# Attention and FFN block on one core: another order of the first query heads, of the weight splits and of the last scores

### What is the reference?

```python
xn = _layernorm(x, axis=-1)
q = (xn @ Wq.T) ; q = q * cos + _rotate_half(q) * sin
k_r = rotate(xn @ Wkr.T)                 # 32 of 64 frequencies of each key head
c_kv = xn @ Wdk.T ; k_c = c_kv @ Wupk.T ; v = c_kv @ Wupv.T
k = repeat(merge(k_r, k_c), 4) ; v = repeat(v, 4)
attn = softmax(where(causal, q @ k.T * scale, -1e9))
x = x + (attn @ v) @ Wo.T + (silu(xn @ Wg.T) * (xn @ Wu.T)) @ Wd.T
```

### What was edited?

In the opening, unit 0's last scores stand ahead of query head 5's projection. In the host's model the pieces of query heads 0 to 3 go before everything else that is ready. Query head 5 is rotated in buffers of its own (`spare_turn`), and VectorE waits there no longer for head 4's split. ScalarE evaluates one exponential on one column as the heads begin. In the last four steps scores stand at 0.7 of their former place, and in the last step with tiles W stands first. In chunk 0 of the first stage the weight splits of ScalarE and VectorE stand at other places: two ahead of the first transposed group, the others between the rotations.

```diff
--- before.py
+++ after.py
@@ -105,7 +105,7 @@
 PLACES = (("S", 0, 0.0), ("W", 0, 0.15), ("S", 1, 0.2), ("S", 2, 0.3), ("S", 3, 0.7), ("Q", 0, 1.0))
 LAG = 3
 OPENING = [("Q", 0, 0), ("Q", 1, 0), ("Q", 2, 0), ("S", 0, 0), ("Q", 3, 0), ("S", 0, 1), ("Q", 4, 0),
-           ("S", 0, 2), ("Q", 5, 0), ("S", 0, 3)]
+           ("S", 0, 2), ("S", 0, 3), ("Q", 5, 0)]
 
 
 def product_order(units):
@@ -127,8 +127,10 @@
                 continue
             if 0 <= n < units:
                 at = place * len(tiles) if k >= EARLY else 0.0
+                if kind == "S" and k >= UNITS - AHEAD:
+                    at *= 0.7
                 if kind == "W":
-                    at = min(at, first_pv + 0.4)
+                    at = min(at, first_pv + 0.4) if k < units else 0.0
                 step.append((at, 2 if at >= len(tiles) else 0, order, (kind, n, j)))
                 if kind == "Q" and blocks in (2, 3, 4):
                     step.append((len(tiles) - 0.6, 0, order, ("QF", n, j)))
@@ -147,6 +149,11 @@
 
 
 URGENT = {"T": 0, "PV": 0, "W": 0, "NORM": 0, "INV": 1, "QL": 1, "EXP": 2, "S": 2, "Q": 3}
+
+
+def rank(kind, n):
+
+    return -1 if kind in ("Q", "QL") and n < AHEAD else URGENT[kind]
 
 
 def followers(kind, n, j):
@@ -210,7 +217,7 @@
     while calendar:
         now, _, what, item = calendar.pop(0)
         if what == "ready":
-            ready[item[0][0]].append((URGENT[item[0][1]], now, next(serial), item))
+            ready[item[0][0]].append((rank(*item[0][1:3]), now, next(serial), item))
         elif what == "free":
             busy[item] = False
         elif what == "done":
@@ -296,6 +303,7 @@
         prob = [sb("short_prob", 23 * KB, [P, GRP, SHORT]), sb("long_prob", 35 * KB, [P, GRP, S])]
         acc = sb("acc", 51 * KB, [P, TB, D])
         late_qT = sb("late_qT", 67 * KB, [P, GRP, 2, 512], F32R)
+        spare_turn = sb("spare_turn", 79 * KB, [P, 2, 512])
 
         wkr = sb("wkr", 83 * KB, [P, 2, KC, 512], F32R)
         x_in = sb("x_in", 99 * KB, [P, CT, D])
@@ -468,6 +476,8 @@
 
             if 0 < n < AHEAD:
                 return prob[1][:, n, 0:512], prob[1][:, n, 512:1024]
+            if n == AHEAD + 1:
+                return spare_turn[:, 0], spare_turn[:, 1]
             return q_cos[:], q_sin[:]
 
         def early_x(sp):
@@ -680,12 +690,14 @@
             def chunk(c):
                 for n in range(G_XT, GROUPS):
                     if c == 0:
-                        if n < G_CT:
-                            split_weights(pieces[n:n + 1], w_hi)
+                        if n == G_XT:
+                            split_weights(pieces[0:3], w_hi)
+                        elif n == G_XT + 2:
+                            split_weights(pieces[3:4], w_hi)
                         elif n in (G_CT, G_CT + 1):
                             split_weights(key_pieces[n - G_CT:n - G_CT + 1], wk_hi)
-                        elif n in (G_KR, G_KR + 1):
-                            split_weights(pieces[KC + n - G_KR:KC + n - G_KR + 1], w_hi)
+                        elif n == G_KR:
+                            split_weights(pieces[KC:], w_hi)
                     if n == G_CT + 2 and c:
                         store_ff(c - 1)
                     if n == G_V:
@@ -800,19 +812,21 @@
 
             def projections(c):
                 for n in range(G_XT, GROUPS):
-                    if c == 0 and n in (G_KR, G_KR + 1):
-                        split_weights((KC + n - G_KR,))
+                    if c == 0 and n == G_XT:
+                        split_weights((0, 1))
                     elif c and n == G_CT:
                         finish_ffn(c - 1)
                     if G_KR <= n < G_KN:
                         turn_keys(c, n - G_KR)
+                        if c == 0 and n in (G_KR, G_KR + 2):
+                            split_weights((KC + (n - G_KR) // 2,))
                         if n > G_KR:
                             keys_lo(c, n - G_KR - 1)
                         continue
                     dst = xT[:, :, n - G_XT] if n < G_CT else cT[:, :, n - G_CT] if n < G_KR else stage[:, n % RING]
                     split_lo(c, n, dst[:, HI], dst[:, LO])
-                    if c == 0 and n < G_CT:
-                        split_weights((n - G_XT,))
+                    if c == 0 and n in (G_XT + 1, G_XT + 2):
+                        split_weights((n - G_XT + 1,))
                     if n == G_KN:
                         keys_lo(c, TURNS - 1)
                     if n >= G_V and c + 1 < CHUNKS:
@@ -1000,6 +1014,7 @@
                         .then_inc(q_split, 1)
 
         def heads_scalar(act):
+            nc.scalar.activation(rsum[:, 0:1], power[:, 0:1], ACT.Exp)
             for kind, n, j in ORDERS["act"]:
                 if kind == "EXP":
                     hd, W = n * GRP + j, key_blocks(n) * P
@@ -1052,8 +1067,10 @@
                     x = n // AHEAD % 2 * CHUNK
                     cos, sin = (qtab[:, i, x:x + CHUNK] for i in range(2))
                     dve.wait_ge(q_done, n + 1)
-                    if n >= AHEAD:
-                        dve.wait_ge(q_split, 1 if n == AHEAD else n)
+                    if n >= AHEAD + EARLY:
+                        dve.wait_ge(q_split, n)
+                    elif n == AHEAD:
+                        dve.wait_ge(q_split, 1)
                     elif n == 1:
                         dve.wait_ge(xT_stored, 16 * CHUNKS)
                     bank = query_bank(n)
```

### Where does the old version spend its time?

One profiled execution on the slowest core, in us unless ns is written; L12 is line 12 of the kernel. 1 busy time (PEld: TensorE's weight loads), 2 busy tenths in 40 slices (PEclk: granted clock), 3 DMA queues, 4 the chain that ended last, 5 costly groups with the idle time before them and its releaser, 6 DMA issues.

```text
span 2360.0 us, 33501 instructions
## 1 busy us (share of the span) xinstructions
PE 2318.7 (98%) x11776; PEld 1962.5 (83%) x11776; DVE 1485.3 (63%) x3630; ACT 1133.7 (48%) x2219; POOL 950.6 (40%) x803
## 2 busy tenths in 40 slices
PE   7999999998999999999999999999999999999998
PEld 6888888876888888888888888888888888888887
DVE  5453444435667676767676666667666767676765
ACT  3534535254445454545454544455444545454544
POOL 3000010103445454545454554545454545454542
PEclk9999999999999999999999999999999999999999
DMA  6766777798131313130312243321313131313010
GB/s 241 260 247 210 279 231 265 263 317 288 36 107 37 108 45 108 36 117 31 114 53 99 81 161 91 106 98 46 107 41 111 37 108 36 117 46 107 27 54 19
DMA packets 107814, 288.43 MB, mean 122 GB/s; under 512 B 8832, under 2 KB 41600, under 8 KB 96640
## 3 DMA queue, kind: packets, MB, share of 16 engines
q1 hardware_dynamic: 105536, 282.10, 35.1%
q10 hardware_dynamic: 2112, 4.19, 0.5%
HBM read 202.38 MB, written 83.89 MB: 121 GB/s over the span
## 4 chain that ended last, share of the span: by engine, by line
PE 86%; DMA 4%; DVE 4%; issue 3%; ACT 2%; POOL 1%; DVEq 0%; POOLq 0%; ACTq 0%; SPq 0%
PE ob L1153 16%; PE scores L1127 16%; PE qb L1107 14%; PE ob L1168 13%; PE ptb L1139 10%; PE ring L875 6%; PE ring L892 6%; DMA ff_raw<-in_ffw 3%; PE down L901 3%; PE ring L927 2%; DVE pT L1067 1%; ACT ff_w L661 1%; ACT long_prob L1009 1%; DVE q_sin L1062 0%; DVE q_sin L1061 0%
## 5 line engine op out<-in xcount | busy, mean ns | idle before, releaser
L1024 ACT ACTIVATE pT<-ptb 128x512 fp32r<-128x512 f32 x576 | 335.8, 595 | 466.3 <-PE ptb L1139 463.8
L1153 PE MATMUL ob<-pT,v_sb 128*128 128x512 f32 x1728 | 477.8, 403 | 0.0
L1067 DVE TENSOR_TENSOR pT<-ptb,pT 128x512 fp32r<-128x512 f32 x576 | 391.1, 688 | 98.0 <-ACT pT L1024 94.3
L995 POOL TENSOR_TENSOR q_cos<-q_cos,q_sin 128x512 f32<-128x512 f32 x125 | 161.8, 1294 | 531.0 <-DVE q_cos L1063 531.0
L989 POOL TENSOR_TENSOR long_prob<-long_prob,rinv 128x384 f32<-128x384 f32 (+3 forms) x256 | 304.6, 1203 | 171.8 <-DVE rinv L1085 171.8
L1107 PE MATMUL qb<-xT,wq 128*128 128x512 f32 x1488 | 366.7, 390 | 0.0
L989 POOL TENSOR_TENSOR short_prob<-short_prob,rinv 128x512 f32<-128x512 f32 (+3 forms) x256 | 278.5, 1095 | 190.6 <-DVE rinv L1085 188.0
L1153 PEld LDWEIGHTS ob<-pT,v_sb 128*128 128x128 f32 x1728 | 307.2, 189 | 48.2
L1127 PE MATMUL scores<-kT,late_qT 128*128 128x384 f32 (+3 forms) x1536 | 343.9, 359 | 0.0
L1107 PEld LDWEIGHTS qb<-xT,wq 128*128 128x128 f32 x1488 | 278.2, 188 | 57.9
L1009 ACT ACTIVATE long_prob<-long_prob,nmax 128x384 f32<-128x384 f32 (+3 forms) x256 | 205.2, 802 | 171.4 <-DVE nmax L1046 168.9
(11 more groups left out here) (98 smaller groups left out, 2991.7 us busy)
## 6 DMA issues: line engine op xcount, KB each, us to landing
wq<-w_parts SPq DMA_DIRECT2D x126, 512.0 KB, 3.8
w_parts<-stage SPq DMA_DIRECT2D x32, 1024.0 KB, 5.0
ff_raw<-in_ffw SPq DMA_DIRECT2D x56, 384.0 KB, 3.9
k_parts<-stage SPq DMA_DIRECT2D x128, 128.0 KB, 2.4
v_parts<-stage SPq DMA_DIRECT2D x32, 512.0 KB, 3.6
w_raw<-in_wqo SPq DMA_DIRECT2D x32, 512.0 KB, 6.1
kT<-k_parts SPq DMA_DIRECT2D x32, 512.0 KB, 6.0
v_sb<-v_parts SPq DMA_DIRECT2D x16, 1024.0 KB, 8.3
```

The source lines that it names most:

```text
L995: nc.gpsimd.tensor_tensor(qc, qc, qs, ALU.add).then_inc(q_turned, 1)
L1024: nc.scalar.activation(pT[:, t % 4, HI], ptb[t % 2][:], ACT.Copy).then_inc(pT_hi, 1)
L1067: nc.vector.tensor_tensor(pT[:, t % 4, LO], ptb[t % 2][:], pT[:, t % 4, HI].bitcast(F32), ALU.subtract).then_inc(pT_split, 1)
L1153: mm = nc.tensor.matmul(ob[:], v_sb[e % 2][:, x, j], pT[:, t % 4, y], start=(j == 0 and (x, y) == (HI, HI)), stop=(is_last(kind, n, j) and ...
```

### How long did it take before?

| | before |
|---|---|
| median of 3 runs | 2359.44 us (2357.46 to 2359.61) |
| profiled execution, its own time | 2361.81 us |
| its span | 2360.0 us |
| TensorE busy | 2318.7 us (98%) |
| VectorE busy | 1485.3 us (63%) |
| ScalarE busy | 1133.7 us (48%) |
| GpSimd busy | 950.6 us (40%) |
| granted TensorE clock, mean | 0.996 |

### Faster or slower?

The edit hardly moved the run time (-0.37%).

| | before | after |
|---|---|---|
| median of 6 runs | 2358.82 us (2356.86 to 2359.61) | 2350.26 us (2347.96 to 2350.68) |
| ratio after / before | | 0.9963, 95% interval 0.9951 to 0.9976 |
| profiled execution, its own time | 2361.81 us | 2350.06 us |
| its span | 2360.0 us | 2348.3 us |
| TensorE busy | 2318.7 us | 2312.7 us |

The change is faster by 8.6 us. The profiled execution of before was 2.2 us slower than the slowest of the timed ones, so the two traces, 11.7 us apart, show about 3 us more than the change is worth. Where the kernels of other traces run the same code in a stretch, their times are given too. The same 11,776 matmuls kept TensorE busy for 6.0 us less after the change, and its gaps came to 5.7 us less (41.3 to 35.6 us).

What follows compares the result with a forecast made beforehand. The prediction took TensorE's gaps of about 41 us as the bound, of which only part could be won back. Its terms 2.1 + 4 + 3 = 9.1 us gave 2350.3 us, range 2345.5 to 2355.5.

Steps and rivals of the forecast that it cites:

- the opening: Chunk 0 of the projections: spreading the weight splits between rotations ends a 1.6 us wait and brings first products forward; 2.1 us.
- the start of the heads: Unit 0 and query head 5: own buffers remove a 4.79 us TensorE wait, a new gap takes some back; net 4 us.
- the end: Last units: normalisation waits of 3.6 us together shrink, an output projection starts earlier, transposes lose about 1 us; net 3 us.
- The limit: Whole kernel: TensorE busy 2318.7 of 2360.0 us, so only part of about 41 us of gaps can be won back.
- the one wait for the rotation: Chunk 0: key products wait 1.6 us for the second key group's rotation, behind two value-weight splits on VectorE; it goes.
- the wait of 4.79 us: Start of the heads: TensorE waits for the score reduction queued behind head 5's rotation on VectorE; own buffers remove it.
- The new gap: Before head 5's projection, unit 0's last scores need head 3's low part: up to 2 us, after about 1.04 us saved.
- The clock: Start of the heads: matmuls after the long gap are slow too, and part of that comes back; no size of its own.
- the waits for GpSimd shrink: Last units: two waits for GpSimd's normalisation, 3.6 us together, shrink when the scores go earlier.
- put in front: Last units: output projection starts right after oT, at 2337.4 not 2339.89; transposes lose it as cover, about 1 us.
- The risk that didn't come: Heads behind the opening, 1760 us: one host-side model orders three engines; shifted choices could bring short waits, then 2361 us.

### Why was the prediction right on the time, and where its terms were not?

**The time.** 2350.3 us was forecast, 2350.26 us measured. The forecast sum was 9.1 us: 2.1 for the opening, 4 for the start of the heads, 3 for the end. Three kernels, each with one of the parts alone, gave ratios to before of 0.9984 (splits), 0.9986 (start of the heads) and 0.9988 (end): 3.8, 3.3 and 2.8 us of 2359.46 us, together 9.9 us, where all of the change gave 8.6 us. The parts add up within intervals of about 2 us each. Those intervals hold every forecast term, so the times alone refute none; the traces do for some. That the total came out within 0.1 us is luck: the opening gave more than its term, and the start of the heads and the end got theirs in part by another way than was said.

**The main cause.** The change wins because it shortens or removes waits of TensorE in three short stretches and because TensorE's granted clock was higher behind the shorter waits (1.00 against 0.87 at the start of the heads). Between the second and the third stretch nothing is lost: from unit 0's output projection to one 875 us later it is 875.50 us before and 875.33 us after. TensorE's gaps and busy time in the two traces, in us:

| stretch | gaps before | gaps after | busy before | busy after |
|---|---|---|---|---|
| start to query head 0 | 18.14 | 14.25 | 537.49 | 537.28 |
| to unit 0's output projection | 7.39 | 6.37 | 31.57 | 27.83 |
| to unit 124's transposes | 7.55 | 7.83 | 1688.48 | 1687.92 |
| to unit 126's transposes | 1.21 | 0.07 | 30.26 | 30.18 |
| to unit 127's output projection | 3.90 | 3.93 | 27.85 | 26.43 |
| to the end | 3.15 | 3.20 | 3.01 | 3.01 |

The largest part is the order of the weight splits in chunk 0, and it is gaps. Alone it took the kernel from 2359.46 to 2356.42 us. Query head 0 started at 550.40 and 551.53 us in the two traces with the new splits, at 553.97 to 556.24 us in the six with the old ones, 4.1 us in the mean; the gaps ahead of it came to 14.3 and 14.7 us, against 16.4 to 18.4 us.

**The limit was set in the wrong place.** The forecast said that the change can only win back part of the 41 us of gaps. Of the 11.7 us between the two traces, gaps are 5.7 us; 6.0 us are busy time of the same matmuls, 3.7 us at the start of the heads and 1.4 us in the last stretch but one. The forecast did say that matmuls behind a long gap are slow and that part of that comes back, but gave it no size. The timed runs show the clock too: its mean was 0.996 to 0.998 in 54 runs of before on two chips, and 0.999 in all six of the kernel after.

**The opening was undersized.** The forecast took 1.6 us for the one wait for the rotation and 0.5 us for earlier first products, 2.1 us. The direction and the mechanism were right: the wait went, and the first products came 0.7 to 0.9 us earlier. The term measured 4.1 us at query head 0, and 3.8 us (1.7 to 5.9) in time. Before, TensorE began the key products at 37.33 us and the value products at 51.17 us, 13.84 us for 48 products. With the splits moved alone that was 11.21 us (35.87 to 47.08). The 2.6 us are the wait of 1.64 us, a second wait of 0.69 us that shrank to 0.17 us, and 0.47 us since the 48 products ran in one piece of 11.04 us and not in two of 2.88 and 8.63 us. The rest is in the 24 us ahead of it: the rotated key products began at 24.99 us and not at 26.45 us.

The reading of the rotation's delay was incomplete as well. Of the two splits, the first stood ahead of the first rotation and only the second between the two. VectorE stood idle for 3.87 us in front of that one, for the high part from ScalarE, whose copy stood behind that of the first rotated group. In the timeline of before:

```profile
35.44 1.90 ACT L651 ACTIVATE wupv<-w_raw 128x2048 fp32r<-128x2048 f32 x1
37.37 2.29 DVE L745 TENSOR_TENSOR wupv<-w_raw,wupv 128x2048 fp32r<-128x2048 f32 x1 [3.87 <-ACT wupv L651]
39.70 0.69 DVE L828 TENSOR_TENSOR k_sin<-ring,ktab 64x512 f32<-64x512 f32 x1
```

With the splits moved, ScalarE makes that copy at 27.48 us. ScalarE's new order and VectorE's were not measured apart.

**The start of the heads: a step failed.** The forecast said that head 5's own buffers remove the wait of 4.79 us, and made them the source of the 4 us. The kernel with the buffers alone had that wait down to 1.63 us and no gain that can be told from none (ratio 0.9995, 0.9987 to 1.0004). Two things took it back. GpSimd brought unit 0's last normalisation late, behind head 5's split, and the transposes waited 2.04 us in place of 0.44 us. And the granted clock was 0.50 to 0.52 from 579 to 589 us: twelve products with v took 4.48 us, and 3.00 us in the kernel after, at 1.00. The kernel with the new orders and without the buffers also had 1.63 us, and no wait for GpSimd: unit 0's last scores no longer queue behind head 5's rotation on VectorE, nor their normalisation behind head 5's split on GpSimd. From query head 0 to unit 0's output projection, in us:

| kernels | stretch | gaps | busy | granted clock |
|---|---|---|---|---|
| neither orders nor buffers (four traces) | 37.33 to 38.96 | 7.39 to 7.81 | 29.52 to 31.57 | 0.87 to 0.91 |
| buffers alone | 37.56 | 5.97 | 31.59 | 0.86 |
| orders alone | 35.77 | 6.32 | 29.45 | 0.95 |
| orders and buffers | 35.74 | 6.32 | 29.42 | 0.95 |
| all of the change | 34.20 | 6.37 | 27.83 | 1.00 |

So the orders do it without the buffers. The sum of the gaps is 1.0 to 1.5 us smaller with them; the rest is busy time, at a higher clock. The busy time also varies by 2 us between the four traces with the same code here, and the intervals of the timed ratios of buffers alone and orders alone overlap; that the orders are worth more rests on one trace with the buffers alone and on three with the orders. With the orders in place the buffers are worth at most 0.66 us by an estimate from the kernel after: head 4's split ended at 574.59 us, and head 5's rotation had begun at 573.93 us.

**The new gap was sized well.** Up to 2 us was forecast in front of unit 0's last scores, 2.24 us was measured. Head 3's low part came 18.56 us after the first query projection in place of 19.59 us, about the 1.04 us of one normalisation that were forecast. The net of 4 us is 3.3 us (1.2 to 5.2) with this part alone; the pair of traces has 4.8 us, of which 1.0 us is gaps.

**The clock was right in kind.** Before, the granted clock was 0.55 and 0.50 in 580 to 585 and 585 to 590 us, behind the gap; after, it was 1.00 in both. These windows of the trace of before and then of the one of after show it (stretch, length, busy us of each engine, PEclk, DMA share, GB/s):

```profile
580.00:585.00 5.00, 3.32 (x9) 2.60 (x9) 3.33 (x18) 3.18 (x8) 3.30 (x3) 0.55 0.57 225
585.00:590.00 5.00, 4.05 (x17) 3.60 (x18) 2.46 (x9) 2.77 (x8) 3.40 (x5) 0.50 0.00 0
```

```profile
576.00:581.00 5.00, 2.96 (x20) 2.50 (x20) 3.71 (x19) 4.06 (x12) 4.15 (x5) 1.00 0.52 205
581.00:586.00 5.00, 4.30 (x24) 3.57 (x24) 2.62 (x7) 2.65 (x6) 1.54 (x2) 1.00 0.00 0
```

0.50 is the lower of the two levels, 1.2 of 2.4 GHz. The Trainium skill, page "TensorE: Matmul & The Clock Gate", section "Part 1: The HAM clock gate (the "warmup" mystery)", puts it as "the default state is throttled, and activity releases the throttle"; the two stretches agree, 0.50 behind a gap of 4.79 us and 1.00 where no gap was over 2.24 us. The length of the gap doesn't settle it alone: with the buffers alone it was 0.50 behind gaps of 1.63 and 2.04 us.

**The end: right in sum, wrong in one step.** The forecast said that the waits for GpSimd shrink, which held: 1.21 us went, and 2.38 us fell to 1.22 us in the kernel with only the scores earlier. It also said that the output projection of the unit before the last, put in front, gains more by its early start than the transposes lose by missing their cover. This failed. With the projection in front, the stretch from the last products of unit 126 to the last projection took 19.58 us; with the scores moved alone it took 18.15 us. Before it was 20.79 us, and 19.19 us in a trace of the same order in which the clock stayed at 1.00. So the projection in front costs 1.4 us: it has to wait 1.41 us for oT (the split result of the products with v), where the transposes could start after 1.22 us, it leaves a gap of 0.98 us behind the first two transposed blocks, and the busy time is 0.25 us longer. In the last unit the kernel after has as many us of gaps as before (3.93 and 3.90); its gain there is the clock, which fell behind the wait of 2.38 us in four of five traces and behind the new waits in none of three. The gain in gaps at the end is the wait of 1.21 us for GpSimd in front of unit 125's transposes. In time the two kernels can't be told apart (2357.56 us and ratio 0.9988 with both, 2355.19 us and ratio 0.9985 with the scores alone).

**The risk that didn't come.** The forecast couldn't cost later choices of the host model. The order of TensorE and the lists of the other three engines changed only at pieces of the units 0 and 1, of the query heads 3 and 5 and of the last six units, and the 875 us stretch above shows nothing new between them.

**What stays open.** The early exponential moved ScalarE's table load of 1.28 us out of the way (554.64 us, ahead of the first query split, before at 566.08 us, ahead of the first exponential). Its share wasn't measured by itself, nor that of the rank without the order of the products. How much of the higher clock the change brings every time, and how much was chance, isn't known either.

### What carries over to other kernels?

Where a long wait ends at one engine's piece, look which pieces stand behind it on every engine's queue before giving it a buffer: the buffer took 3.16 us from the wait for VectorE, half of it came back as a wait for GpSimd, and no gain in time could be told. Putting the awaited piece ahead of its neighbour shortened the same wait without a buffer. Compare gaps and busy time of a stretch separately: half of the difference between the two traces here was matmuls at a higher clock, not gaps. A late piece can cost more than its one wait: count the time from the first to the last product of the group (2.6 us here), not the longest gap (1.64 us). Moving a product to the front pays only if its inputs are there when the engine comes free; otherwise leave the work that is ready ahead of it as cover.

### What did the runs show of the hardware that was not expected?

**The clock fell in one execution and not in another for the same gaps.** The kernel with the start of the heads alone and the one with all of the change have the same gaps there (2.24 us, then 1.6 and 1.66 us). In the first the granted clock was 0.66 in 575 to 580 us and head 5's twelve projection matmuls took 4.07 us; in the second it was 1.00 and they took 2.89 us. With head 5's buffers alone, whose gaps there were 1.63 and 2.04 us, it was 0.52 and 0.50 over 10 us. The wait of 2.6 to 2.9 us in front of unit 124's transposes stood in every trace; the clock in 2280 to 2300 us was 0.91 in six of them and 1.00 in two, and from unit 124's transposes to unit 126's the old order took 31.47 us (before, 0.91) or 29.87 us (the kernel with the orders alone, 1.00), the new one 30.25 us (after, 0.91) or 28.67 us (scores alone, 1.00). So the earlier scores are worth 1.2 us at either level, and the clock 1.6 us by chance. The clock goes with the spread of a kernel's times: of eleven runs of the kernel with the start of the heads alone, the three fastest (2352.96 to 2354.04 us) had a mean clock of 0.999, the three slowest (2358.68 to 2360.00 us) 0.997.

**GpSimd's addition took longer beside VectorE's long subtraction.** The addition of a rotated key group took 1.29 us with VectorE idle (at 33.58 us of the kernel before), 1.67 us between VectorE's short operations, and 3.27 us while VectorE split value weights. Timeline of 8 to 48 us of the kernel after:

```profile
30.48 2.28 DVE L757 TENSOR_TENSOR wupv<-late_raw,wupv 128x2048 fp32r<-128x2048 f32 x1
30.65 3.27 POOL L642 TENSOR_TENSOR k_cos<-k_cos,k_sin 128x512 f32<-128x512 f32 x1 [5.54 <-DVE k_cos L844]
...
34.98 1.67 POOL L642 TENSOR_TENSOR k_cos<-k_cos,k_sin 128x512 f32<-128x512 f32 x1 [1.06 <-DVE k_cos L844]
```

The Trainium skill, page "GPSIMD Engine Reference", section "8. Key points", says that GpSimd shares its SBUF interfaces with VectorE and contends with VectorE instructions that have two SBUF inputs. The subtraction has two, and the 3.27 us against 1.29 us agree. The new places of the splits made two such additions slow, and TensorE didn't wait for them.
